# Turning the probabilities ahead of the scores of two units on, in a masked-attention loop

### Which function is being tuned?

```python
def _L0_attn_ref(x, edge_index, Wq, bq, Wk, bk, Wv, bv, Wo, bo, gamma, beta):
    ...
    scores = jnp.einsum('bnhd,bmhd->bhnm', q, k) * scale      # 8 heads of 8 features
    diag = jnp.arange(n)
    mask = jnp.zeros((n, n), bool).at[diag, diag].set(True)
    mask = mask.at[edge_index[0], edge_index[1]].set(True)
    scores = jnp.where(mask[None, None], scores, -jnp.inf)
    w = jax.nn.softmax(scores, axis=-1)
    attended = jnp.einsum('bhnm,bmhd->bnhd', w, v).reshape(b, n, D)
    out = attended @ Wo + bo
    return _layer_norm(out + x, gamma, beta)
```

### What does the change do?

TensorE's step u first turns the probabilities of unit u and then issues the scores of unit u+2. No instruction, operand or wait is added or removed, and no other engine's order changes.

```diff
             for u in range(NU0 + 16):
+                if u < NU0:
+                    turn_probs(u)
                 if u + 2 < NU0:
                     scores(u + 2)
-                if u < NU0:
-                    turn_probs(u)
                 for n, at in near_sides(u):
```

### Where does the old version spend its time?

One profiled execution on the slowest core, in us unless ns is written; L12 is line 12 of the kernel. 1 busy time (PEld: TensorE's weight loads), 2 busy tenths in 40 slices (PEclk: granted clock), 3 DMA queues, 4 the chain that ended last, 5 costly groups with the idle time before them and its releaser, 6 DMA issues. The chain is left out here.

```text
span 1746.6 us, 24722 instructions
## 1 busy us (share of the span) xinstructions
PE 1513.5 (87%) x8256; PEld 667.8 (38%) x8256; DVE 1198.3 (69%) x2539; ACT 1025.7 (59%) x1762; POOL 756.5 (43%) x777
## 2 busy tenths in 40 slices
PE   0999975988846999999999689989999899599998
PEld 0666655544522333333333343323333233233333
DVE  4466678878755677777777455656666666588885
ACT  1444444766723587777777335545555455688875
POOL 2666772656204556656656102111121111355555
PEclk9999988999977999999999789999999999799999
DMA  9544020000004755565555000000000000365665
GB/s 233 105 79 79 2 94 4 1 1 1 1 2 102 155 135 124 123 135 127 131 127 118 1 1 0 1 1 1 1 1 1 1 1 1 80 129 112 142 131 120
DMA packets 92181, 113.65 MB, mean 65 GB/s; under 512 B 42809, under 2 KB 48657, under 8 KB 90769
## 3 DMA queue, kind: packets, MB, share of 16 engines
q1 hardware_dynamic: 84664, 107.14, 28.7%
q10 hardware_dynamic: 3288, 4.80, 0.9%
q0 software_dynamic: 4096, 0.07, 0.2%
HBM read 92.92 MB, written 8.78 MB: 58 GB/s over the span
## 5 line engine op out<-in xcount | busy, mean ns | idle before, releaser
L1266 POOL TENSOR_TENSOR f_total<-f_total,f_term 128x512 f32<-128x512 f32 (+1 forms) x286 | 360.5, 1261 | 289.9 <-DVE f_term L1238 274.7
L1091 ACT ACTIVATE f_hid<-bank,bias 128x1024 f32<-128x1024 f32 (+1 forms) x312 | 326.1, 1075 | 87.1 <-PE bank L940 84.9
L940 PE MATMUL bank<-f_XT,f_w 64*128 64x512 f32 (+1 forms) x1248 | 313.2, 613 | 13.4 <-ACT f_hid L1091 13.3
L2384 DVE TENSOR_REDUCE a_nm<-bank 128x1 f32<-128x1024 f32 (+5 forms) x204 | 206.0, 1023 | 138.9 <-PE bank L2210 76.3
L2297 ACT ACTIVATE a_prb<-bank,a_nm 128x1024 f32<-128x1024 f32 (+5 forms) x204 | 194.5, 954 | 169.6 <-DVE a_nm L2384 168.8
L952 PE MATMUL bank<-f_hid,f_w 128*64 128x512 f32 (+1 forms) x1248 | 291.9, 588 | 0.2 <-DVE f_term L1238 0.2
L1238 DVE SCALAR_TENSOR_TENSOR f_term<-bank,bias,f_wb 128x512 f32<-128x512 f32 (+1 forms) x286 | 205.8, 725 | 109.3 <-PE bank L952 95.6
L2210 PE MATMUL bank<-a_QT,a_KT 64*128 64x512 f32 (+4 forms) x848 | 211.6, 572 | 40.9 <-ACT a_prb L2297 38.8
L2148 POOL TENSOR_SCALAR a_vs<-Y,a_fc,a_tot 128x64 f32<-128x64 f32 x192 | 72.6, 393 | 324.4 <-DVE a_tot L2350 318.2
L2232 PE MATMUL bank<-a_prb,a_vs 128*64 128x512 f32 (+4 forms) x848 | 182.4, 537 | 0.9 <-POOL a_vs L2148 0.9
L940 PEld LDWEIGHTS bank<-f_XT,f_w 64*128 64x128 f32 x1248 | 104.5, 187 | 159.0 <-ACT f_hid L1091 77.9
(11 more groups left out here) (291 smaller groups left out, 2136.1 us busy)
## 6 DMA issues: line engine op xcount, KB each, us to landing
f_wb<-f_gates_dram SPq DMA_DIRECT2D x156, 512.0 KB, 6.8
edge_cells_dram<-blank ACTq DMA_DIRECT2D x4, 1024.0 KB, 10.0
img_row<-img_col SPq DMA_DIRECT2D x4, 841.0 KB, 12.4
img_col<-img_col SPq DMA_DIRECT2D x4, 840.8 KB, 8.9
img_row<-img_col SPq DMA_DIRECT2D x4, 826.5 KB, 15.5
img_col<-in_x_dram SPq DMA_DIRECT2D x4, 784.0 KB, 8.4
edge_cells<-edge_cells_dram SPq DMA_DIRECT2D x3, 1024.0 KB, 8.2
out_dram<-H SPq DMA_DIRECT2D x9, 256.0 KB, 10.2
```

The costliest lines, as they stand in the source:

```text
L940: mm = e.matmul(hidden_bank[n % 2][:, h, 0:w], w1[h * D:(h + 1) * D, x, :], XT[h * D:(h + 1) * D, s * BANK:s * BANK + w], start=True, stop ...
L1091: e.activation(hid[n % HR][:, :, 0:w], hidden_bank[n % 2][:, :, 0:w], func, bias=bcol(name + "_b1", x)).then_inc(S["act_done"], 1)
L1266: e.tensor_tensor(total[s % 2][:, 0:w], total[s % 2][:, 0:w], term[k % TR][:, 0:w], ALU.add).then_inc(S["summed"], 1)
L2384: e.tensor_reduce(nm[t % RT][:, s:s + 1], src, axes, ALU.max, negate=True).then_inc(Z["max_ready"], 1)
```

### How long did it take before?

| | before |
|---|---|
| median of 3 runs | 1752.67 us (1749.87 to 1753.97) |
| the profiled execution | 1748.35 us |
| its span | 1746.6 us |
| granted TensorE clock, mean | 0.951 |
| TensorE / VectorE / ScalarE / GpSimd busy | 87% / 69% / 59% / 43% |
| near loop, maximum of unit 0 to maximum of unit 63 | 308.31 to 488.56 us |

### What happened to the run time?

New time over old: 1.0558, so slower.

| | before | after |
|---|---|---|
| median | 1753.32 us (4 runs, 1749.87 to 1755.88) | 1849.93 us (4 runs, 1845.55 to 1858.92) |
| the profiled execution | 1748.35 us | 1845.55 us |
| its span | 1746.6 us | 1843.8 us |
| granted TensorE clock, mean | 0.951 | 0.933 |
| near loop, maximum of unit 0 to maximum of unit 63 | 308.31 to 488.56 us (180.25) | 309.86 to 578.36 us (268.50) |

The ratio is 1.0558, with a 95% interval of 1.0516 to 1.06. Of the 97.2 us that the span grew, 88.3 lie between the maxima of units 0 and 63, 1.5 ahead of them and 7.4 behind.

A forecast was written before the change was run, and what follows sets the result against it. Near loop bound by chains between TensorE, VectorE and ScalarE; a moved wait closes a serial loop: +57 us there, about 4 for start and last two units, perhaps 2 for far moments, +63 us, so 1816 us, range 1800 to 1833.

The forecast's parts named there:

- The loop of one unit: Near loop, plain units: TensorE waits for VectorE's copy with scores(u+2) behind it, closing a serial loop of 3.65 us.
- Units with sums over values: Near loop, seven units: the sums' 3.57 us replace the wait; with turning and scores about 5.4 us each.
- The output steps: Near loop: the later output steps, like the far tokens' statistics and GpSimd's work, fit into the new gaps.
- the sum: Near loop 52 x 3.65 + 7 x 5.4 = 227.6 us against 170.65, +57 us; with smaller terms +63 us.
- the far moments: Four near-loop steps in which VectorE has the far moments: perhaps 2 us more.
- The clock: TensorE's longer pauses could lower its granted clock somewhat; no size given, left to the range.
- the likeliest case: Whole kernel: 1816 us, the predicted time; slower was given 0.95.
- The other side: Plain units: TensorE starts 0.6 us earlier, winning about 0.15 us in some 35, for about 1747 us; faster 0.02.

### Why the direction was right and the size was too small

**Main cause.** Turning unit u takes two halves, and the second needs the bank that VectorE empties only behind the maximum of unit u+1. In the old order the scores of unit u+2 were issued ahead of that wait. In the new order they stand behind it: in the trace they start only 0.55 us after the second half that waited, and the maximum of u+2 starts 1.08 us after them. The plain unit grew from 1.84 to 3.60 us. Adding only that wait ahead of the scores, with the old order of the work, took the kernel from 1751 to 1806 us; moving VectorE's copy ahead of the maximum that held it up, in the new order, took it from 1850 back to 1786 us. Both runs together show that most of the 97 us is this wait, 55 to 64 us of it; the figures include the clock, which was 0.94 in the near loop before, 0.86 after, 0.90 with the wait alone and 0.92 with the early copy. With TensorE's pauses filled by matmuls of no use, at a granted clock of 0.99, the new order still cost 73 us. With the early copy 34 us are left: its plain units take 2.62 us on the mean, and in its trace ScalarE's copy and both halves of the turning stand ahead of the scores in the chain that leads from the exponentials of one unit to those two units on.

The Trainium skill, in "Perfetto Trace Analysis", section "Optimization Strategy", tells the reader to find the gaps of the engine in question and "determine what is blocking execution by identifying the semaphore or semaphores it's waiting on". Here the source decides it: the second half of the turning waits for its exponential and for VectorE's copy, and the 1.57 us gap that the new order opened ends 0.15 us after that copy, although the trace names the exponentials.

**The loop of one unit was forecast at 3.65 us: right.** It measured 3.60 us at the full clock: 1.14 to the copy, 0.83 to the second half, 0.55 to the scores, 1.08 to the next maximum. Units with sums over values were forecast at 5.4 us and took 5.56 us at the full clock, 5.78 where an output step came ahead of the sums.

**The output steps were said to fit into the new gaps: wrong.** VectorE's gap lies between its copy and its next maximum, but its output work waits for an output step of TensorE that stood behind the scores, at the very end of that gap. Reciprocal, product and statistics (0.55 and 0.97 us) then delayed the maximum. The six units with that step took 33.8 us where 6 x 3.65 = 21.9 were summed, and the three with the output product 13.2 instead of 11.0: 14 us missed. In a run with five more matmuls of no use in each pause of TensorE, at nearly the full clock, the six took 29.2 us; about 9 us are thus the output steps' own and 5 the clock's. With the output steps issued ahead of the turning all nine took 3.60 us. The trace of before had shown the same wait already: there the nine units took 41.1 us, and VectorE stood up to 3.73 us ahead of the reciprocal with the maximum behind it. The change added only 5.9 us to them, to 47.0; the sum had let them fall to 32.9. Asking only how long the gap is, and not when the work that should fill it becomes free, was the error. The statistics alone, and the far moments, did fit; of the 2 us put down for the latter hardly any was needed.

**The clock was left to the range and not put in the sum: wrong in size, and the largest part of the miss.** The prediction said that longer pauses could lower TensorE's clock "somewhat". In the near loop the granted clock fell from 0.94 to 0.86; nine of the ordinary units took about 4.78 instead of 3.60 us (10.6 us), two of those with sums and several with output steps were longer too, and the last sums, behind the loop, took 6.22 instead of 3.64 us. With five more matmuls in each pause the granted clock was 0.99, the slow units were gone and the kernel took 1824 instead of 1850 us, which lies inside the range forecast. So about 26 us belong to the clock, against 17 us between the likeliest case and the upper end of the range. The Trainium skill, in "TensorE: Matmul & The Clock Gate", section "A second HAM failure mode: psum-queue depth-cycling", describes a kernel in which small idle times of TensorE between its groups of matmuls make the clock swing between the two levels; this trace agrees, with plain units of 4.78 us, mostly in pairs, between longer runs at 3.60 us. The rows for a price were in the trace of before: the first unit's eight transposes took 1.91 us there, in a stretch at 0.58, and those of later units 1.04 us at 1.00.

**Where the difference between 63 us (forecast) and 97 us (measured) went.** Unit by unit against the run with the pauses filled, the clock cost 12.0 us in the 44 ordinary units, 2.0 in those with sums, 4.6 in the six with an output step and 2.6 in the last sums: 21 us in the profiled execution (26 by the medians of all runs). With 9 us of output steps and 2 us in the units with sums that makes 32 of 34. The rest is small only on balance. Ahead of the loop and behind it the span grew by 1.5 and 7.4 us, where the sum had nothing; without the last sums that is about 6 us, against some 4 us that the sum had too much (0.05 us in each plain unit and the far moments). These 6 us were not followed, and the runs of before alone spread over 6 us.

**The other side was argued from a condition that was not the one in the way.** As the way to a faster kernel it was said that the first half needs only the first exponential and could start 0.6 us earlier if VectorE's copy were there. With the copy made early, TensorE still paused 1.07 us ahead of the turning in every second unit, for ScalarE's copy of the other bank, which stands behind both exponentials. That kernel took 1786 us against 1751 before, so this way did not lead to a faster one.

### What carries over to other kernels?

When two blocks of instructions change places on an engine that works in order, list every wait of the block that moves ahead, and for each ask what its releaser stands behind on its own engine; if that is something the second block must feed, a loop of one iteration closes, and its length is a sum of rows. A gap found in that loop is free only for work whose input is ready when the gap begins. And a loop that gets pauses on TensorE should be priced at both clock levels: filling the pauses with matmuls whose result is thrown away is a cheap way to measure the clock's part.

### What was not expected of the hardware?

The same loop, with TensorE's pauses in every unit, ran at either level. Between 320 and 350 us the granted clock was 0.72, between 500 and 550 us 1.00, and plain units with the same instructions took 4.78 or 3.60 us. The four runs of the changed kernel order by their mean clock: 1845.55 us at 0.933, 1845.86 at 0.932, 1854.01 at 0.926, 1858.92 at 0.923. With the pauses filled all four lay within 1.3 us, at 0.955 or 0.956. What decides between the levels in a stretch of equal units stays open here.
